# Filling an adaLN mixer/FFN pipeline: modulation rows in halves, keys first, and the second batch's running sums behind the first batch's third mixer step

### What does this kernel compute?

```python
mod = (silu(c) @ wmod).reshape(16, 6, 1, 256)
sa, ca, ga, sb, cb, gb = (mod[:, i] for i in range(6))
ga = (2*(ga >= 0) - 1) * maximum(abs(ga), 0.25)          # gb the same way
h = layernorm(x) * (1 + ca) + sa
# mixer
q, k, v = split(rms(h) @ w_qkv.T, 3);  q = rms(q);  k = rms(k)
w = exp(k)
y = sigmoid(q) * (cumsum(w * v) / (cumsum(w) + 1e-6))    # sums over the tokens
u, g = split(y @ w_swiglu.T, 2)                          # 2 x 1024 features
x = x + ga * (h + (u * silu(g)) @ w_out.T)
# feed-forward, 1024 hidden features
h = layernorm(x) * (1 + cb) + sb
x = x + gb * ((silu(h @ w_gate.T) * (h @ w_up.T)) @ w_down.T)
```

### What does the change do?

The modulation rows of batch 0 are loaded and spread in two halves (scale, then shift), and those of batch 1 are spread over the partitions by a matmul with a row selector (`second`) from the rows of all batches. The products of batch 0 are computed keys first, then values, then queries, each in its own bank; the gate products and the rows of the second branch are cut into pieces placed between other work. The orders of ScalarE, VectorE and GpSimd are changed with it, chunks 5 and 6 are split by GpSimd after `y` of batch 0, and `T(1)` stands behind `S(0,2)`. Cut to its core:

```diff
-WARMUP = 8
+WARMUP = 7
@@ DMA queue
-            load_wrow(0)
+            load_wrow_half(1, wscale_loaded)
             load_x(at(0))
-            chunks(0, 1, 2, 3, 4)
+            load_wrow_half(0, wshift_loaded)
+            chunks(0, 1, 2)
             load_x(at(1))
...
@@ GpSimd
             ln1_scale(0)
-            pool.wait_ge(h_done, TPB)
-            split(3, 4)
+            rms_scale(at(0))
+            qk_scale_first(1, rk_ready)
             ln1_scale(1)
-            rms_scale(at(0))
-            split(5)
-            qk_scale_first(1, rk_ready)
-            split(6)
+            split(3)
+            pool.wait_ge(wwlo_ready, 1)
+            split(4)
             qk_scale_first(0, rqk_ready)
             kv_first()
             rms_scale(at(1))
+            pool.wait_ge(y_ready, 1)
+            split(5, 6)
+            qk_scale(1)
+            split(7)
+            pool.wait_ge(ww_sum, 2)
+            split(8)
             ln1_scale(2)
-            pool.wait_ge(y_ready, 1)
-            split(7)
-            qk_scale(1)
-            split(8)
-            pool.wait_ge(ww_sum, 2)
             split(9, 10)
             low(s_step(0, 0), 0)
@@ ScalarE
+            rep_part(0)
             split(0)
-            rep_part(0)
+            rep_part(1)
             split(1, 2)
             hT_hi_part(at(0))
+            h_squares(at(0))
             split(3)
-            rep_part(1)
+            squares_first(1)
             split(4)
-            h_squares(at(0))
-            rows_part(0)
-            split(5)
-            qk_squares(at(0), 0, 0)
-            split(6)
-            h_squares(at(1), [0])
-            qk_squares(at(0), 1, 1, (1, 0))
-            hT_hi_part(at(1))
             exp_first()
             ww_hi_first()
+            hT_hi_part(at(1))
+            squares_first(0)
+            kv_first()
             tanh_q_first()
-            h_squares(at(1), [1])
-            kv_first()
-            rms_prep(at(1))
-            rows_part(1)
+            gate_first()
+            h_squares(at(1))
+            split(5)
             qk_part(at(1), 0, 0)
+            yT_hi_first()
+            split(6)
+            v_out_part(at(1), 0, 0)
+            qk_part(at(1), 1, 1)
+            v_out_part(at(1), 1, 1)
             split(7)
-            qk_squares(at(1), 1, 1, (0,))
-            yT_hi_first()
-            v_out_part(at(1), 0, 0)
-            qk_squares(at(1), 1, 1, (1,))
-            qk_out_part(at(1), 1, 1)
-            v_out_part(at(1), 1, 1)
-            split(8)
             exp_part(at(1))
             tanh_s(0, 0)
+            rows_part()
+            split(8)
             split(9)
             gate_out_part()
             ww_hi_part(at(1))
@@ VectorE
             ln1_stats(at(0))
-            split(0)
-            ln1_h(at(0), rows1)
-            split(1, 2)
+            ln1_scaled(at(0), rows1)
+            ln1_shifted(at(0), rows1)
+            split(0, 1)
             hT_lo_part(at(0))
-            ln1_stats(at(1))
+            split(2)
+            rows_first()
             rms_prep(at(0))
-            ln1_h(at(1), rows2)
-            ln1_bn(at(2))
-            qk_args_first()
-            ln1_var(at(2))
+            ln1_bn(at(1))
+            qk_args_first(1)
+            ln1_var(at(1))
+            ln1_scaled(at(1), rows_ps)
+            wv_first()
+            ln1_shifted(at(1), rows_ps)
+            ww_lo_first()
             hT_lo_part(at(1))
-            wv_first()
-            ww_lo_first()
+            qk_args_first(0)
             ww_sum_part(at(0))
             y_first()
+            rms_prep(at(1))
             yT_lo_first()
             gate_sign()
+            ln1_stats(at(2))
+            gate_rows()
             qk_args(at(1))
-            gate_rows()
             wv_part(at(1))
             ww_sum_part(at(1))
             tanh_gate(0, 0)
@@ TensorE
-            keep_clock(acc_d, 2)
-            A(at(0))
-            pe.wait_ge(silu_ready, 1)
-            all_rows(0, acc_o, wrow)
-            wait_weights(pe, MIX0)
-            pe.wait_ge(rep_ready, 4)
-            Q(at(0), 0, 0)
-            Q(at(0), 1, 1)
+            pe.wait_ge(silu_ready, 1)
+            all_rows()
+            A(at(0))
+            pe.wait_ge(cst_ready, 2)
+            pe.wait_ge(whi_ready, 1)
+            keep_clock(acc_d, 2)
+            Q_first()
+            pe.wait_ge(wgate_loaded, 16)
+            gate_features(range(2))
+
+            pe.wait_ge(w_ready, TPB)
             A(at(1))
-            pe.wait_ge(wgate_loaded, 16)
-            gate_features()
-            pe.wait_ge(wrow_loaded[1], 16)
-            pe.wait_ge(row_step, 2)
-            all_rows(1, acc_o, wrow)
+            gate_features(range(2, GATE_CH))
             T_first()
-            pe.wait_ge(qk_out, 2)
-            pe.wait_ge(v_out, 2)
+            pe.wait_ge(v_out, TPB)
             Q(at(1), 0, 0)
             Q(at(1), 1, 1)
+
+            pe.wait_ge(qk_out, TPB)
+            pe.wait_ge(wrow_loaded, 16)
+            all_rows([0])
             Y_first()
+            all_rows([1])
             S(0, 0, TPB + 1)
             gate_turn()
             S(0, 1, TPB * 2)
+            S(0, 2, None)
             T(at(1))
-            S(0, 2, None)
             O(0, 0)
```

More of the change, by code:

```diff
@@ L166, in adaln_kernel @@
         wgate = act[:, :, :]
-        c_rep = junk[:, :, :].rearrange("p k (e m) -> p k e m", e=2)
+        c_rep = junk[:, :, 0:P]
+        second = gb_out[0:NBATCH, P:2 * P]
         gate_rows_sb = gb_out[0:GATE_CH * NBATCH, 0:P]
@@ L184, in adaln_kernel @@
         first_ps = [acc_d, mps[1]]
+        rep_ps = [up_ps[0], up_ps[1]]
+        q_ps, rows_ps = acc_o, acc_d
         gate_raw = mps[0][:, 0:GATE_CH * NBATCH]
@@ L191, in adaln_kernel @@
         c_loaded = sem("c_loaded")
-        wrow_loaded = [sem(f"wrow_loaded{r}") for r in range(2)]
+        wscale_loaded = sem("wscale_loaded")
+        wshift_loaded = sem("wshift_loaded")
+        wrow_loaded = sem("wrow_loaded")
         wgate_loaded = sem("wgate_loaded")
@@ L209, in adaln_kernel @@
         crep_ready = sem("crep_ready")
-        rep_ps = sem("rep_ps")
+        rep_made = sem("rep_made")
         rep_ready = sem("rep_ready")
+        rows_made = sem("rows_made")
         mod_ps = sem("mod_ps")
@@ L224, in adaln_kernel @@
         wplo_ready = sem("wplo_ready")
+        k_ps = sem("k_ps")
         rk_ready = sem("rk_ready")
@@ L329, in hT_home @@
         def hT_home(b):
-            return (mps[1], h2T_hi, h2T_lo) if isinstance(b, int) and b == 1 else (mps[0], hT_hi, hT_lo)
+            return (up_ps[1], h2T_hi, h2T_lo) if isinstance(b, int) and b == 1 else (mps[0], hT_hi, hT_lo)
         def wait_weights(eng, col):
@@ L465, in chunks, with load_wrow_half @@
                     load_chunk(c)
-            def load_wrow(r):
-                sp.dma_start(wrow, wmod_dram[r]).then_inc(wrow_loaded[r], 16)
+            def load_wrow_half(k, loaded):
+                sp.dma_start(wrow[:, :, half(k)], wmod_dram[0][:, :, half(k)]).then_inc(loaded, 16)
             def store_rows(r):
@@ L479, in _ @@
             sp.dma_start(c_sb[:, :, :], cT_dram).then_inc(c_loaded, 16)
-            load_wrow(0)
+            load_wrow_half(1, wscale_loaded)
             load_x(at(0))
-            chunks(0, 1, 2, 3, 4)
+            load_wrow_half(0, wshift_loaded)
+            chunks(0, 1, 2)
             load_x(at(1))
-            chunks(5)
+            chunks(3, 4)
             sp.dma_start(wgate, wmod_dram[2]).then_inc(wgate_loaded, 16)
-            chunks(6, 7, 8)
-            sp.wait_ge(h_done, TPB)
-            load_x(at(2))
[L489 to L493, removed]
+            chunks(5, 6, 7, 8)
+            sp.wait_ge(mod_ps, 1)
+            sp.dma_start(wrow, wmod_dram[1]).then_inc(wrow_loaded, 16)
+            chunks(9, 10)
+            store_rows(0)
+            load_x(at(2))
+            chunks(11)
             load_x_again(0)
@@ L736, in rep_part @@
             def rep_part(e):
[L738 to L742, removed]
+                se.wait_ge(rep_made, e + 1)
+                se.activation(rows1[:, half(1 - e)], rep_ps[e][:, 0:D], ACT.Copy, scale=0.5,
+                              bias=1.0 - e).then_inc(rep_ready, 1)
             def h_squares(B, tiles=range(TPB)):
@@ L750, in h_squares @@
                     elif b:
-                        se.wait_ge(hsq_ready, TPB * b)
-                        se.wait_ge(sq_done, TPB * (t + 1))
+                        se.wait_ge(sq_done, 2 * TPB)
                     else:
-                        se.wait_ge(rep_ps, 2)
+                        se.wait_ge(rep_made, 2)
                     se.activation(junk[:, t, :], hx[:, B[4], t, :], ACT.Square,
@@ L771, in v_out_part, with squares_first @@
                               scale=r1[:, B[2], t:t + 1]).then_inc(v_out, 1)
+            def squares_first(s):
+                for t in range(TPB):
+                    if s:
+                        src = up_ps[t][:, half(1)]
+                        se.wait_ge(k_ps, t + 1)
```

(159 more changed lines are left out.)

### What does the profiler show before the change?

One profiled execution on the slowest core, in us unless ns is written; L12 is line 12 of the kernel. 1 busy time (PEld: TensorE's weight loads), 2 busy tenths in 40 slices (PEclk: granted clock), 3 DMA queues, 4 the chain that ended last, 5 costly groups with the idle time before them and its releaser, 6 DMA issues.

```text
span 644.6 us, 14257 instructions
## 1 busy us (share of the span) xinstructions
PE 637.5 (99%) x5117; PEld 619.2 (96%) x5117; DVE 515.4 (80%) x940; ACT 297.4 (46%) x687; POOL 305.7 (47%) x264
## 2 busy tenths in 40 slices
PE   8899999999999999999999999999999999999998
PEld 5799999999999999999999999999999999999997
DVE  6898888779787778878879786888878878586465
ACT  6866654353534525354353634435354353533222
POOL 4786854453545444354543535444354543434320
PEclk9999999999999999999999999999999999999999
DMA  8455023242312424132242312424132242213100
GB/s 318 159 152 140 1 63 104 74 125 63 94 47 84 106 74 118 32 101 67 74 122 73 97 38 74 111 73 122 39 100 57 57 106 57 60 32 74 43 22 21
DMA packets 48713, 54.34 MB, mean 84 GB/s; under 512 B 5568, under 2 KB 29952, under 8 KB 48672
## 3 DMA queue, kind: packets, MB, share of 16 engines
q1 hardware_dynamic: 48528, 53.74, 30.0%
q10 hardware_dynamic: 144, 0.13, 0.1%
HBM read 39.34 MB, written 14.52 MB: 84 GB/s over the span
## 4 chain that ended last, share of the span: by engine, by line
PE 95%; DVE 2%; POOL 1%; ACT 1%; issue 1%; POOLq 0%; DVEq 0%; ACTq 0%
PE bank L1517 18%; PE bank L1518 18%; PE bank L1519 18%; PE bank L1542 9%; PE bank L1543 9%; PE bank L1544 9%; PE bank L1620 3%; PE bank L1622 3%; PE bank L1621 3%; POOL a_lo L551 1%; PE bank L1737 1%; PE bank L1742 1%; PE bank L1600 1%; POOL w_lo L346 1%; DVE den L1252 1%
## 5 line engine op out<-in xcount | busy, mean ns | idle before, releaser
L551 POOL TENSOR_TENSOR a_lo<-act,a_hi 128x512 fp32r<-128x512 f32 x123 | 166.4, 1353 | 219.9 <-ACT a_hi L728 218.3
L728 ACT ACTIVATE a_hi<-act 128x512 fp32r<-128x512 f32 x127 | 80.2, 631 | 220.0 <-DVE act L1067 219.9
L1517 PE MATMUL bank<-yT_hi,w_hi 128*128 128x256 f32 x512 | 143.4, 280 | 1.1 <-DVE yT_lo L1215 1.1
L1518 PE MATMUL bank<-h2T_lo,w_hi 128*128 128x256 f32 x512 | 143.4, 280 | 0.0
L1519 PE MATMUL bank<-h2T_hi,w_lo 128*128 128x256 f32 x512 | 143.1, 279 | 0.0
L1517 PE MATMUL bank<-h2T_hi,w_hi 128*128 128x256 f32 x512 | 143.1, 279 | 0.0
L1518 PE MATMUL bank<-yT_lo,w_hi 128*128 128x256 f32 x512 | 142.9, 279 | 0.0
L1519 PE MATMUL bank<-yT_hi,w_lo 128*128 128x256 f32 x512 | 142.8, 279 | 0.0
L1542 PE MATMUL bank<-w_hi,a_hi 128*128 128x256 f32 x496 | 139.4, 281 | 0.3 <-POOL a_lo L551 0.2
L1543 PE MATMUL bank<-w_lo,a_hi 128*128 128x256 f32 x496 | 139.5, 281 | 0.0
L1544 PE MATMUL bank<-w_hi,a_lo 128*128 128x256 f32 x496 | 139.4, 281 | 0.0
(11 more groups left out here) (163 smaller groups left out, 1046.1 us busy)
## 6 DMA issues: line engine op xcount, KB each, us to landing
rows<-mod_rows SPq DMA_DIRECT2D x30, 256.0 KB, 3.8
stage<-weights SPq DMA_DIRECT2D x27, 256.0 KB, 5.0
h_blocks_dram<-stage SPq DMA_DIRECT2D x104, 64.0 KB, 1.8
stage<-h_blocks_dram SPq DMA_DIRECT2D x26, 256.0 KB, 3.2
hx<-x SPq DMA_DIRECT2D x16, 256.0 KB, 4.1
x_again<-x SPq DMA_DIRECT2D x16, 256.0 KB, 3.9
out<-x SPq DMA_DIRECT2D x15, 256.0 KB, 2.1
y_blocks_dram<-stage SPq DMA_DIRECT2D x52, 64.0 KB, 1.8
```

The lines of the kernel that those rows point to most:

```text
L551: pool.tensor_tensor(a_lo[:, s, :], act[:, s % NACT, :], a_hi[:, s, :].bitcast(F32), ALU.subtract).then_inc(alo_ready, 1)
L728: se.activation(a_hi[:, s, :], act[:, s % NACT, :], ACT.Copy).then_inc(ahi_ready, 1)
L1517: pe.matmul(out, w_hi[:, c:c + P], hi, start=k == 0, stop=False)
L1518: pe.matmul(out, w_hi[:, c:c + P], lo, start=False, stop=False)
```

### How long did it take before?

| | before |
|---|---|
| time, median of 3 runs | 647.39 us |
| time of the profiled execution | 646.36 us |
| its span in the profile | 644.6 us |
| TensorE (PE) busy | 637.5 us (99%) |
| VectorE (DVE) busy | 515.4 us (80%) |
| GpSimd (POOL) busy | 305.7 us (47%) |
| ScalarE (ACT) busy | 297.4 us (46%) |
| granted TensorE clock, mean | 0.999 |

### What was predicted before the run?

With TensorE busy 637.5 of 644.6 us, only waits ahead of batch 1's first mixer step count. `y` 2.3 us later, less about 0.5 slack, is 1.8; arguments half a microsecond sooner leave 1.3: 647.4 + 1.3 = 648.7 us, range 645.3 to 650.8.

### Did it help?

About level: a run takes 0.46% more time than it did.

| | before | after |
|---|---|---|
| time, median of 6 runs | 647.33 us | 650.18 us |
| ratio to before | 1 | 1.0046 (95% interval 1.0032 to 1.0061) |
| profiled execution, its span | 646.36, 644.6 us | 649.51, 647.8 us |
| PE, DVE busy | 637.5, 515.4 us | 637.1, 521.2 us |
| first mixer step `S(0,0)` starts | 28.51 | 27.89 |

A forecast was written before the change was run, and what follows sets the result against it.

The forecast's parts named there:

- The end moves with the first mixer step of batch 1: After the fill TensorE's work is fixed, so the end moves by as much as batch 1's first mixer step.
- `S(0,0)` starts about 1.7 us earlier, near 26.8: Batch 0's first mixer step: starts about 1.7 us earlier than 28.51, as rows, keys and running sums come sooner.
- The gain doesn't survive, as `S(0,2)` needs the gated activations of `S(0,0)`: Batch 0's third mixer step: VectorE gates behind batch 1's weighting, so it stays near 35 us, against 35.29 before.
- The late `T(1)` costs VectorE about 2.3 us: Batch 1's running sums end near 38.8 us, denominators wait, and `y` comes about 2.3 us later, near 47.6.
- TensorE has 0.5 us of slack there, and the arguments may come half a microsecond sooner; 1.3 us remain: At batch 1's `y`: slack leaves a slip of 1.8 us; arguments half a microsecond sooner leave 1.3 us.
- The strongest other way: Batch 1's arguments some 3 us earlier, no wait at `S(0,2)`, `T(1)` order costs less: 645.5 us; no separate chance given.

### Why was the prediction right, and which of its terms were off?

The main cause of the loss is the place of the second batch's running sums `T(1)`. Behind the first batch's third mixer step `S(0,2)` they reach VectorE too late: it stands idle for 2.24 us ahead of batch 1's denominators, on a stretch where it has no other marked gap until `y` of batch 1. All four kernels that were run with this order have this idle of 2.24 us, and none of the four with `T(1)` ahead has it. Moving only `T(1)` in the kernel before cost 2.0 us between executions with a drop of the clock (648.69 to 650.70) and 2.5 us between those without (646.55 to 649.04, the latter of two runs), and it lengthened the way from the first batch's first mixer step to the second batch's by 2.30 us. The whole change lengthened it by 3.59 us (19.22 to 22.81): besides the 2.30, the first step starts 0.62 us earlier, which is lost again in the wait ahead of `S(0,2)`, and `S(0,2)` itself starts 0.65 us later. The time went from 647.33 to 650.18 us.

Point by point:

- **The end moves with the first mixer step of batch 1.** Right. Over eight kernels with spans from 644.6 to 649.7 us, the part of the span behind that step was 596.9 to 597.1 us.
- **`S(0,0)` starts about 1.7 us earlier, near 26.8.** Too much: it started at 27.89, 0.62 us earlier. The step also needs a bank that ScalarE frees by copying the values of batch 1; in the new order of ScalarE that copy stands behind the rounding of a weight chunk (26.59 to 27.21 us) and ended at 27.58. The profile names a GpSimd split as the releaser of this wait, which the step doesn't need; in seven of the eight profiles the step starts 0.31 or 0.32 us behind the end of that copy. Nor is the 0.62 us steady: in the two other profiles of the new fill without a drop of the clock the step started at 28.55 and 28.75, and there TensorE, which waits for the load of `wmod`, began the second half of batch 0's modulation rows 0.7 to 0.8 us later (6.60 and 6.70 against 5.88). The error had no effect, as TensorE waited 2.06 us two steps later.
- **The gain doesn't survive, as `S(0,2)` needs the gated activations of `S(0,0)` and these stand behind the weighting of batch 1.** The mechanism was right. The size was not: "near 35" was 35.94, 0.65 later than before. The arguments of that weighting came at 29.47 and not at 28 to 29, and the sums were done 0.71 us later (33.38 against 32.67). ScalarE then rounded them at 33.83 us instead of 32.77, 0.35 us of which is its own order, as the rows of the second branch and one more chunk had been put ahead. The low part made from them was 0.37 us shorter (0.73 against 1.10).
- **The late `T(1)` costs VectorE about 2.3 us.** As a term by itself this was right: 2.30 us on the way between the two first steps, with that order alone. In the changed kernel it came on top of the 0.65 us above, and the denominators were late by 3.00 us. (`T(1)` ended at 35.45 us before, not at 35.29, which changes nothing in the sum.)
- **TensorE has 0.5 us of slack there, and the arguments may come half a microsecond sooner; 1.3 us remain.** This is the step that failed, in both terms that were taken off. The arguments came 0.88 us later than before (29.47 against 28.59), not sooner. And there was no slack: the denominators were late by 3.00 us and the first mixer step of batch 1 by 2.97. In the kernel before TensorE began to transpose `y` 0.05 us behind its end, and stood idle only for 0.21 us between there and that step, ahead of the last output products, which wait for GpSimd's low part of the fourth mixer step. That low part hangs on VectorE's gating and moved with it, from an end at 46.08 to 49.07 us. So 1.3 us was forecast and 2.85 us measured, over twice as much. That 650.18 us lies in the stated range is owed to the width of the range, which went up to 650.8.
- **The strongest other way, that batch 1's arguments come some 3 us sooner, with batch 0's `y`, and TensorE reaches `S(0,2)` without a wait,** did not come: batch 0's `y` was 1.14 us sooner (25.35 against 26.49), the arguments were later, and the wait at `S(0,2)` was 2.06 us.

What the prediction left out is that the new order of GpSimd is a second chain of nearly the same length. With `T(1)` put back ahead of `S(0,2)` in the changed kernel only 1.0 us came back (650.15 to 649.18 us without a drop of the clock), since GpSimd then worked without a marked gap from 34.72 to 49.82 us on weight splits and low parts. When one weight split was moved ahead of batch 1's sums and the scale of batch 2 behind the last low part, the same move of `T(1)` gave back 2.3 us (651.08 to 648.76), though both of these kernels lost about a microsecond elsewhere, as VectorE's weighting of batch 1 then ran beside two splits of GpSimd (2.39 us instead of 1.30). With the arguments put first, batch 2's scale later and ScalarE's orders cleared, but GpSimd's splits left as they were, it took 648.74 us, against 646.97 for the kernel before in the same series; putting `T(1)` behind again cost 1.25 us. So the place of `T(1)` costs 2.0 to 2.5 us in the old fill and in the new one with GpSimd lightened, 1.0 to 1.25 us where GpSimd's splits stay behind the sums, and undoing it alone doesn't bring the old time back. What stays open is which of the two weight chunks that were moved behind the first batch's `y` makes GpSimd's backlog, and why the new fill, freed of all of this, would not start `S(0,0)` much sooner.

### What carries over to other kernels?

A saving at the head of a pipeline counts only as far as the first wait on something that didn't move with it: look in the profile for the next wait that is released by another engine's chain, and put the forecast there. When a small operation feeds an engine that has no gaps behind it, moving it behind a long step can cost that engine most of the step (here 2.3 of 2.9 us). Before a slack is subtracted, follow every input of the step (here the low parts from GpSimd as well as `y`), as several chains can be late together; then undoing one of them returns only the distance to the next. And before small differences are compared, sort the executions by their mean granted clock: by its median the kernel before lost 3.3 us with only `T(1)` moved (647.35 to 650.65), like with like 2.0 to 2.5.

### What did the runs show of the hardware?

**VectorE and GpSimd hold each other up on some operations.** A product of VectorE with both inputs in SBUF (128 x 256) took 0.41 us free. Where it met one GpSimd split it took 0.96 us, so that the two products of the weighting took 1.30 us together. Where each of the two met a split they took 0.96 and 1.51 us, 2.39 together. In these cases each product ended 0.27 or 0.28 us behind the end of the split that it met. The low part of the weighted sums (128 x 512, both inputs in SBUF) took 0.73 us where GpSimd was at a small operation and 1.07 to 1.10 beside its splits, and ended 0.55 us behind the split. The other side is slowed as well: of two GpSimd splits in a row the second took 1.48 or 1.74 us instead of 1.30 there. Operations with one input in PSUM kept their 0.68 us beside GpSimd. The Trainium skill, page "SBUF — State Buffer", section "Who interferes with whom", says that a VectorE instruction with two SBUF inputs contends with a GpSimd instruction that reads SBUF, and that the shared ports are an exclusive lock, so that whichever issues second is blocked; by these numbers the trace agrees.

**The granted clock fell in some executions, behind the same work.** The kernel before with `T(1)` moved, by stretch (busy time of each engine, its instructions, PEclk, share of the DMA engines, GB/s):

```profile
18.00:20.00 2.00, 2.00 (x20) 1.95 (x19) 1.80 (x8) 1.44 (x3) 1.66 (x2) 1.00 1.02 382
20.00:22.00 2.00, 2.00 (x4) 0.25 (x2) 1.70 (x4) 1.84 (x5) 0.93 (x2) 0.60 0.75 226
22.00:24.00 2.00, 2.00 (x7) 1.11 (x6) 0.72 (x2) 0.44 (x3) 0.00 (x0) 0.54 0.22 83
```

TensorE was at the 1.2 GHz level for most of 20 to 24 us, though its busy time shows no gap there; from 24 us on the clock was 1.00 again. In all four profiles with the drop the narrow gate products (128 x 16) stand shortly ahead of it, but they stand at the same place in the profiles without it. In the kernel before the drop cost about 2.1 us (646.55 to 648.69 us), in the kernel with the new fill and `T(1)` ahead 1.0 us (649.18 to 650.18). By the mean clock it came in 14 of 38 executions of the kernel before, 8 of 10 with `T(1)` moved in the old fill, and 5 of 10 in the new fill with `T(1)` ahead. The Trainium skill, page "TensorE: Matmul & The Clock Gate", section "What's actually happening", describes a gate that sets half or full rate by how busy TensorE has been recently; the trace agrees on the two levels (0.50 from 20 to 22 us in the profile of the new fill with `T(1)` ahead, 1.00 behind it). Why it falls in one execution and not in the next was not tried.
